# Layer-norm roots on ScalarE instead of GpSimd in a gated cross-attention and MLP block

**Profile.** How to read it: one execution, slowest core, us unless ns; L and a number is a source line. 1 busy time by engine, 2 the same in 40 slices (tenths; PEclk the granted TensorE clock), 3 DMA queues, 4 the chain that set the end, 5 groups by cost and what they waited for, 6 DMA issues and landing times.

```text
span 59.4 us, 1621 instructions
## 1 busy us (share of the span) xinstructions
PE 54.9 (92%) x508; PEld 45.7 (77%) x508; DVE 52.0 (87%) x219; ACT 49.0 (82%) x136; POOL 43.2 (73%) x88
## 2 busy tenths in 40 slices
PE   3999999999999899999999999999999999999900
PEld 3989854886979678979986999999699878487800
DVE  4888679999999999999999999999999998929730
ACT  0830477999999999999999999999999999979500
POOL 4987799799999999959989689907829749840000
PEclk9999999999999999999999999999999999999998
DMA  0799999999999400000110004000401304050434
GB/s 0 192 285 342 358 400 419 411 419 413 424 410 413 158 14 6 0 0 11 54 34 0 0 0 171 11 0 11 177 0 55 121 0 177 0 188 11 166 121 144
DMA packets 3466, 9.08 MB, mean 153 GB/s; under 512 B 385, under 2 KB 1026, under 8 KB 3458
## 3 DMA queue, kind: packets, MB, share of 16 engines
q1 hardware_dynamic: 3312, 8.85, 39.6%
q10 hardware_dynamic: 146, 0.13, 0.7%
HBM read 6.88 MB, written 2.10 MB: 151 GB/s over the span
## 4 chain that ended last, share of the span: by engine, by line
PE 47%; DVE 20%; ACT 13%; DMA 7%; POOL 4%; issue 2%; SPq 1%; DVEq 1%
PE bank_O L573 11%; PE bank_H L547 10%; DVE st L679 8%; PE bank_A L511 7%; DMA feed_sb<-in_feed 7%; ACT pr L636 5%; PE bank_A L502 5%; PE bank_S L493 5%; POOL rs L389 4%; DVE sc L723 3%; PE bank_O L561 3%; DVE feed_sb L737 3%; ACT h L661 3%; PE bank_H L531 3%; ACT prT L643 2%; PE bank_T L468 2%
## 5 line engine op out<-in xcount | busy, mean ns | idle before, releaser
L389 POOL TENSOR_TENSOR rs<-ve,half 128x4 f32<-128x4 f32 (+1 forms) x18 | 16.9, 942 | 7.6 <-DVE nm L684 7.3
L661 ACT ACTIVATE h<-bank_H,fb_q 128x512 int8<-128x512 f32 (+1 forms) x26 | 15.7, 661 | 0.0
L402 POOL TENSOR_SCALAR xq<-feed_sb,nm,rs 128x128 int8<-128x128 f32 x29 | 12.8, 457 | 0.6
L636 ACT ACTIVATE pr<-sc,mn 128x120 f32<-128x120 f32 x32 | 12.3, 393 | 0.4 <-DVE mn L723 0.4
L679 DVE BATCH_NORM_STATS2 st<-feed_sb 128x6 f32<-128x256 f32 x32 | 12.2, 417 | 0.2
L547 PE MATMUL bank_H<-xqT,w_q 128*128 128x512 bf16 (+1 forms) x34 | 10.9, 360 | 0.0
L493 PE MATMUL bank_S<-kpT,xaT 128*128 128x120 f32 x64 | 9.8, 279 | 0.0
L394 POOL TENSOR_SCALAR xn<-feed_sb,nm,rs 128x128 f32<-128x128 f32 x21 | 9.4, 455 | 0.4
L511 PEld LDWEIGHTS bank_A<-feed_sb,prT 120*128 120x128 f32 x64 | 8.4, 191 | 1.4 <-ACT prT L643 0.8
L737 DVE SCALAR_TENSOR_TENSOR feed_sb<-bank_A,rec,feed_sb 128x128 f32<-128x128 f32 x32 | 9.1, 341 | 0.4 <-PE bank_A L511 0.3
L493 PEld LDWEIGHTS bank_S<-kpT,xaT 128*128 128x128 f32 x64 | 8.6, 191 | 1.0 <-issue 0.7
(11 more groups left out here) (83 smaller groups left out, 90.9 us busy)
## 6 DMA issues: line engine op xcount, KB each, us to landing
feed_sb<-in_feed SPq DMA_DIRECT2D x3, 752.0 KB, 9.7
out_y<-y_sb SPq DMA_DIRECT2D x7, 256.0 KB, 2.0
feed_sb<-in_feed SPq DMA_DIRECT2D x2, 496.0 KB, 9.5
feed_sb<-in_feed SPq DMA_DIRECT2D x1, 624.0 KB, 11.9
feed_sb<-in_feed SPq DMA_DIRECT2D x1, 514.0 KB, 6.6
feed_sb<-in_feed SPq DMA_DIRECT2D x2, 256.0 KB, 4.5
feed_sb<-in_feed SPq DMA_DIRECT2D x1, 512.0 KB, 8.5
feed_sb<-in_feed SPq DMA_DIRECT2D x1, 504.0 KB, 14.4
```

The lines of the kernel that those rows point to most:

```text
L389: nc.gpsimd.tensor_tensor(rs[:, cols], ve[:, cols], half[:, 0:cols.stop - cols.start], ALU.pow).then_inc(rs_done, 1)
L402: nc.gpsimd.tensor_scalar(low_byte(xq16[g % RING], tile(t)), x_of(t), nm2[:, t:t + 1], root_of(2, t), ALU.add, ALU.mult).then_inc(xq_pool, 1)
L636: nc.scalar.activation(pr[p % PR_RING][:, t % 2, :], sc[p % PR_RING][:, t % 2, :], ACT.Exp, scale=-1.0, bias=mn[:, t:t + 1], accum_out=den ...
L661: nc.scalar.activation(low_byte(h16[g % RING], hcols(c, g)), hidden_ps(c, g), ACT.Relu, bias=fb1_q[:, c:c + 1]).then_inc(h_act[c], 1)
```

**Old kernel.**

| what | before |
|---|---|
| time, median of 3 runs | 61.41 us (61.0 to 61.49) |
| time of the profiled execution | 61.27 us |
| its span | 59.4 us |
| mean granted TensorE clock | 0.995 of full speed |
| PE busy | 54.9 us (92%), 508 matmuls |
| DVE busy | 52.0 us (87%), 219 instructions |
| ACT busy | 49.0 us (82%), 136 instructions |
| POOL busy | 43.2 us (73%), 88 instructions |
| POOL's 18 roots (line 389) | 16.9 us |
| chain that ended last | PE 47%, DVE 20%, ACT 13%, DMA 7%, POOL 4% |

**Computes.**

```python
def layernorm(x): return (x - mean(x)) / sqrt(var(x) + 1e-5)
def proj(x):      return (x @ W1.T + b1) @ W2.T + b2

q, k = proj(layernorm(x)), proj(ctx)
x = x + tanh(g_xattn) * (softmax(q @ k.T / sqrt(128) + mask) @ ctx)
h = relu(Q8(Q8(layernorm(x)) @ Q8(w1).T + Q8(b1)))
x = x + tanh(g_ffn) * (h @ Q8(w2).T + Q8(b2))
```

**Change tried.** The root of a norm becomes exp(-0.5 * ln(scale * var + eps)), as two dependent operations on ScalarE, reading VectorE's statistics directly; VectorE's preparing operation goes. The gates' tanh becomes 1 - 2 / (1 + exp(2g)), with the exponential on ScalarE and the rest on VectorE. The logarithm and the exponential are in one table, which is loaded at the start. One of the byte fills moves from VectorE to ScalarE, `XN`, `XQ` and `RELU` assign tiles and chunks anew (hidden chunks on ScalarE: 26 before, 20 after), `FILLERS` goes from 32 matmuls to 61, and all of `DUE` has new numbers (two lines of it are shown).

```diff
-HBYTES_DVE = 2
+HBYTES_DVE = 1
+HBYTES_POOL = 2
...
-XN = 'PPPPVPVVVVPPPVPVPVVPPPVPPPPPPVPP'
-XQ = 'PPPPPPPPVPPPPPPPPPPPVPPPPPVPPPPP'
-RELU = ['VAAA', 'AAAV', 'AVAV', 'AAVA', 'AAVA', 'AAAA', 'AAVA', 'AAVA', 'VVAA']
+XN = 'VPVVPPVPVVPPPVPPPVPPPPPPVPVPPPPP'
+XQ = 'PPPPPPPPVPPPPPPPPPPPPPPPPPVPPPPP'
+RELU = ['AVVV', 'AVAV', 'AVVA', 'VAVV', 'AAVA', 'AAVA', 'AAVA', 'VAVA', 'AAVA']
...
+GATE_ON = 'ACT'
+ROOTS_ON = 'ACT'
...
-FILLERS = [26, 4, 2]
+FILLERS = [18, 10, 11, 16, 6]
...
+    roots=[10, 30, 100, 150, 190, 200, 240, 310, 330, 400, 470, 480, 580, 600, 670, 770, 830, 880],
-    roots=[30, 60, 100, 110, 160, 190, 200, 240, 260, 350, 360, 410, 480, 520, 560, 600, 650, 690],
...
+            if ROOTS_ON == "ACT":
+                nc.gpsimd.memset(eps_sb[:, 0:1], EPS).then_inc(eps_up, 1)
+                nc.gpsimd.memset(eps_sb[:, 1:2], EPS * ACT_SCALE ** -2).then_inc(eps_up, 1)
...
+            def wait_mean(norm, g):
+
+                if ROOTS_ON == "ACT":
+                    pool.wait_ge(ve1_done if norm == 1 else ve2_done, g + 1)
+
             def normalise_pool(t):
                 wait_root(pool, 1, GROUP[t // 2])
+                wait_mean(1, GROUP[t // 2])
                 nc.gpsimd.tensor_scalar(xn[:, t * D:(t + 1) * D], x_of(t), nm1[:, t:t + 1], root_of(1, t),
                                         ALU.add, ALU.mult).then_inc(xn_pool, 1)
             def quantise_pool(t):
                 g = GROUP[t // 2]
                 wait_root(pool, 2, g)
+                wait_mean(2, g)
...
-                     roots=(roots, [1] * len(ROOTS)),
+                     roots=(roots, [ROOTS_ON == "POOL"] * len(ROOTS)),
...
+            if ROOTS_ON == "ACT":
+
+                nc.scalar.preload_act_table_set("natural_log_exp_and_others")
             nc.scalar.activation(warm[:, :], half[:, 0:1], ACT.Exp)
+            for i in range(HBYTES_DVE + HBYTES_POOL, RING):
+                words = h16[i][:, :].bitcast(F32)
+                nc.scalar.activation(words, half[:, 0:1].to_broadcast([P, words.shape[1]]), ACT.Copy, scale=0.0,
+                                     bias=BYTE_PAIR).then_inc(bytes_act, 1)
...
             def gate():
                 act.wait_ge(gate_mm, 1)
+                if ROOTS_ON == "ACT":
+                    nc.scalar.activation(eg[:, :], bank_S[:, 0:2], ACT.Exp, scale=2.0).then_inc(gated, 1)
+                    return
                 nc.scalar.activation(tg[:, :], bank_S[:, 0:2], ACT.Tanh).then_inc(gated, 1)
                 act.wait_ge(gated, 1)
...
+            def roots_act(b):
+                (norm, g), = ROOTS[b]
+                st, st_done, scale = ((st1, st1_done, 1.0), (st2, st2_done, ACT_SCALE))[norm - 1]
+                lo, hi = 3 * START[g], 3 * START[g + 1]
+                act.wait_ge(st_done, FIRST[g + 1])
+                if b == 0:
+                    act.wait_ge(eps_up, 2)
+                nc.scalar.activation(ve[:, root_cols(norm, g)], st[:, lo + 2:hi:3], ACT.Ln, scale=scale ** -2 / D,
+                                     bias=eps_sb[:, norm - 1:norm]).then_inc(ln_done, 1)
+                act.wait_ge(ln_done, b + 1)
+                nc.scalar.activation(rs[:, root_cols(norm, g)], ve[:, root_cols(norm, g)], ACT.Exp,
+                                     scale=-0.5).then_inc(rs_done, 1)
...
             def copy_probsT(g):
                 act.wait_ge(pT_ready, FIRST[g + 1])
+                if GATE_ON == "DVE":
+                    nc.scalar.copy(prT[g % RING][:, cols(g)], bank_A[0:K, cols(g)]).then_inc(pT_out, 1)
+                    return
                 if g == 0:
-                    act.wait_ge(gated, 1)
+                    act.wait_ge(tanh_up, 1) if ROOTS_ON == "ACT" else act.wait_ge(gated, 1)
                 nc.scalar.activation(prT[g % RING][:, cols(g)], bank_A[0:K, cols(g)], ACT.Copy,
                                      scale=tg[0:K, 0:1]).then_inc(pT_out, 1)
...
-                nc.vector.tensor_scalar(ve[:, root_cols(norm, g)], st[:, lo + 2:hi:3], scale ** -2 / D, EPS * scale ** -2,
-                                        ALU.mult, ALU.add).then_inc(ve_done, 1)
+                if ROOTS_ON == "POOL":
+                    nc.vector.tensor_scalar(ve[:, root_cols(norm, g)], st[:, lo + 2:hi:3], scale ** -2 / D,
+                                            EPS * scale ** -2, ALU.mult, ALU.add).then_inc(ve_done, 1)
                 nc.vector.tensor_scalar(nm[:, of(g, 1)], st[:, lo + 1:hi:3], -1.0, None, ALU.mult).then_inc(ve_done, 1)
...
+            def gate_dve():
+
+                dve.wait_ge(gated, 1)
+                nc.vector.tensor_scalar(eg1[:, :], eg[:, :], 1.0, None, ALU.add).then_inc(gate_cp, 1)
+                dve.wait_ge(gate_cp, 1)
+                nc.vector.reciprocal(eg2[:, :], eg1[:, :]).then_inc(gate_cp, 1)
+                dve.wait_ge(gate_cp, 2)
+                nc.vector.tensor_scalar(tg[:, :], eg2[:, :], -2.0, 1.0, ALU.mult, ALU.add).then_inc(tanh_up, 1)
+                unit = 1.0 / (ACT_SCALE * W_SCALE)
+                nc.vector.tensor_scalar(tg_out[:, :], eg2[:, 1:2], -2.0 * unit, unit, ALU.mult, ALU.add).then_inc(tg_out_up, 1)
```

More of the change, by code:

```diff
@@ L49 @@
     fold_mm2=[20],
[L50 to L76, removed]
@@ L77 @@
-    copy_base=[220],
[L78 to L83, removed]
-    fold_cp1=[20],
-    fold_cp2=[40],
-    normalise_dve=[0, 0, 0, 0, 50, 0, 90, 110, 120, 130, 0, 0, 0, 140, 0, 210, 0, 220, 310, 0, 0, 0, 430, 0, 0, 0, 0, 0, 0, 580, 0, 0],
@@ L87 @@
[L87 to L94, removed]
@@ L95 @@
-    relu_dve3=[0, 550, 650, 0, 0, 0, 0, 0, 0],
-    relu_dve1=[0, 0, 620, 0, 0, 0, 0, 0, 930],
-    relu_dve2=[0, 0, 0, 700, 790, 0, 890, 910, 0],
-    constants=[10],
-    fill_bytes=[20],
-    roots=[30, 60, 100, 110, 160, 190, 200, 240, 260, 350, 360, 410, 480, 520, 560, 600, 650, 690],
-    normalise_pool=[40, 50, 70, 80, 0, 90, 0, 0, 0, 0, 120, 130, 150, 0, 170, 0, 180, 0, 0, 230, 250, 270, 0, 320, 330, 340, 400, 420, 470, 0, 540, 550],
-    widen_weights=[140],
-    quantise_pool=[210, 220, 280, 290, 300, 310, 370, 380, 0, 390, 430, 440, 450, 460, 490, 500, 510, 530, 570, 580, 0, 590, 610, 620, 630, 640, 0, 660, 670, 680, 700, 710],
+    transpose_x=[30, 70, 140, 190, 310, 480, 590, 800, 1080],
@@ new lines @@
+    spread_gates=[40],
+    keep_warm1=[45],
+    project_keys=[50, 60, 110, 150, 240, 380, 540, 700, 960],
+    scores=[80, 90, 100, 160, 210, 250, 260, 390, 400, 550, 580, 710, 740, 900, 980, 1130],
+    keep_warm2=[85],
+    transpose_probs=[120, 170, 180, 280, 290, 410, 420, 560, 570, 720, 730, 920, 930, 1090, 1100, 1230],
+    keep_warm3=[125],
+    attend=[130, 220, 230, 360, 370, 490, 510, 630, 640, 790, 830, 1000, 1010, 1140, 1150, 1270],
+    keep_warm4=[155],
+    fold_base=[200],
+    transpose_xq=[270, 460, 610, 770, 880, 1110, 1240, 1350, 1430],
@@ new lines @@
+    out_base=[300, 600, 810, 940, 1120, 1250, 1370, 1490, 1560],
+    hidden0=[320, 500, 660, 820, 970, 1170, 1280, 1380, 1470],
+    hidden1=[330, 520, 670, 890, 990, 1210, 1320, 1440, 1480],
+    hidden2=[340, 530, 690, 910, 1050, 1220, 1340, 1450, 1500],
+    hidden3=[350, 620, 780, 950, 1070, 1260, 1360, 1460, 1510],
+    mlp_out1=[430, 650, 870, 1040, 1180, 1290, 1400, 1540, 1600],
+    mlp_out2=[440, 750, 850, 1020, 1200, 1310, 1410, 1530, 1590],
+    mlp_out0=[450, 760, 840, 1030, 1190, 1300, 1390, 1520, 1580],
@@ new lines @@
+    mlp_out3=[470, 680, 860, 1060, 1160, 1330, 1420, 1550, 1570],
+    roots=[10, 30, 100, 150, 190, 200, 240, 310, 330, 400, 470, 480, 580, 600, 670, 770, 830, 880],
+    copy_ident=[20],
+    gate=[40],
+    copy_xT=[50, 90, 170, 230, 320, 410, 510, 610, 730],
+    copy_keys=[60, 80, 160, 250, 280, 370, 440, 560, 680],
+    negate_mask=[70],
+    exponentials=[110, 140, 180, 260, 270, 340, 350, 420, 430, 520, 530, 620, 630, 700, 710, 780],
+    scale_weights=[120],
+    copy_probsT=[130, 210, 300, 380, 460, 550, 660, 740, 810],
@@ new lines @@
+    copy_base=[220],
+    copy_xqT=[290, 390, 490, 570, 650, 760, 820, 870, 900],
+    relu0=[360, 450, 540, 0, 690, 790, 850, 0, 930],
+    relu2=[0, 500, 0, 0, 0, 0, 0, 0, 0],
+    relu3=[0, 0, 590, 0, 750, 840, 890, 920, 940],
+    relu1=[0, 0, 0, 640, 720, 800, 860, 910, 950],
+    stats1=[10, 40, 80, 100, 170, 190, 240, 360, 450],
+    fold_cp1=[20],
+    normalise_dve=[30, 0, 60, 70, 0, 0, 120, 0, 140, 160, 0, 0, 0, 220, 0, 0, 0, 250, 0, 0, 0, 0, 0, 0, 490, 0, 590, 0, 0, 0, 0, 0],
+    fold_cp2=[50],
@@ new lines @@
+    row_maxima=[90, 150, 180, 260, 280, 330, 340, 440, 460, 530, 570, 620, 640, 750, 760, 830],
+    reciprocals=[110, 230, 320, 430, 510, 660, 730, 800, 860],
+    gate_dve=[130],
+    residual=[200, 290, 300, 370, 380, 470, 480, 560, 580, 680, 690, 770, 780, 840, 850, 900],
+    stats2=[210, 310, 410, 520, 610, 710, 820, 880, 920],
+    split_base=[270],
+    relu_dve1=[350, 540, 600, 0, 0, 0, 0, 0, 0],
+    relu_dve2=[390, 0, 650, 740, 810, 890, 940, 970, 980],
+    relu_dve3=[400, 550, 0, 720, 0, 0, 0, 0, 0],
@@ new lines @@
```

(38 more changed lines are left out.)

**Forecast.** The prediction took no engine to have much room from 10 us on, with an early chain of waits through two GpSimd roots; 61.4 - 1.3 + 0.5 gave about 60.6 us, range 58.9 to 62.8 us.

**Effect.** New time over old: 1.031, so slower.

The changed kernel took 63.13 us (63.09 to 63.91, four runs), the kernel before 61.45 us (61.0 to 61.95): 1.031 times as long (95% interval 1.026 to 1.036). It is slower by 1.7 us.

What follows compares the result with a forecast made beforehand.

Steps and rivals of the forecast that it cites:

- A root takes 0.36 to 0.40 us of ScalarE's list: ScalarE: each of 18 roots, a logarithm and an exponential, takes 0.40 us or 0.36 us; 7.2 or 6.5 us in all.
- ScalarE's net load: ScalarE: roots added, six ReLU chunks (3.5 us) removed, net 3.0 us more plus a fill; about 1.7 us left after idle time.
- 0.5 us of that on the path: ScalarE after 10 us: of about 1.7 us left, part hides behind PE's backlog of matmuls; 0.5 us lengthens the path.
- 1.3 us saved on the early path by two shorter roots: Early chain of waits: two GpSimd roots of 1.03 and 1.05 us become 0.40 us each, saving 1.3 us.
- Fillers run where TensorE waits anyway: TensorE: the longer fillers should run where it waits anyway; no time was added for them.
- The way to the other side, ScalarE sets the end at 63.5 us: ScalarE, already full, sets the end: the whole 3.0 us stays, about 63.5 us; slower by over 1% had chance 0.29.

**Why the prediction was wrong.**

The prediction was 60.6 us (58.9 to 62.8), faster; measured were 63.13 us. The main cause of the slowdown is the new plan of the engines' lists, that is the new order and assignment with the gates and fills: with every root left out, and nobody waiting for one, the changed kernel still takes 63.25 us, against 61.64 us for the kernel before beside it. The roots have a price of their own in the old order, where ScalarE's list has no room for them. The roots and gates alone, moved to ScalarE there, make 67.0 us out of 61.5 us; 18 pairs of operations in that list, which nobody reads, make 65.9 us out of 61.6 us. The two prices do not add up. The rest of the change (new order, ReLU chunks moved to VectorE, fillers) takes 3.9 of these 5.5 us back (67.0 to 63.1 us), and in that plan leaving out half or all of the roots' work gains 0.7 us at most (62.4 and 63.25 us for 63.13 us).

- **The new order of the steps.** This is the step that failed: the prediction priced the operations that move, but gave the new numbers of all lists no term. With no root in it the new plan lags the kernel before by 1.5 us at the first group's probabilities, and it ends 1.6 us later (63.25 for 61.64 us).
- **A root takes 0.36 to 0.40 us of ScalarE's list.** Nearly right: 0.43 us (21.98 to 22.41 us), 7.7 us for 18. The logarithm is the longer of the two operations, 0.30 us on average, where an exponential on the same statistics without an operand for its bias took 0.21 us. The Trainium skill, "ScalarE: Activation LUTs", section "What ACT_TABLE_LOAD costs", says that each pointer operand of a column adds about 93 ns to such an operation; the 0.09 us between these two agree with it. The two differ in their function as well.
- **ScalarE's net load.** Right in size: busy time rose from 49.0 to 52.6 us, and after 10 us from 44.7 to 46.5 us, so by 1.8 us, where 1.7 us were forecast. In part this is luck, since the roots took 1.2 us more of the list than the 6.5 us that went into the forecast.
- **0.5 us of that on the path.** The reason failed in the old order. The prediction took the backlog of TensorE's matmuls as room behind which ScalarE's work could hide. In the kernel before there was none: the pairs that nobody reads brought 3.6 us more of ScalarE's busy time after 10 us and 0.8 us of waiting, and 4.3 us more of time. It is not what put this time wrong, though: leaving out all roots takes 5.3 us off ScalarE's busy time in the changed kernel and nothing off its time; the chain of waits then goes through TensorE's list instead.
- **1.3 us saved on the early path by two shorter roots.** This failed too. The copy of group 1's transposed input starts 1.3 us earlier (9.00 for 10.30 us), that of group 2 already 1.0 us later (14.43 for 13.39 us), and group 0's transposed probabilities are copied 1.5 us later (12.35 for 10.81 us). A short operation is no short latency in a full list: for group 3, statistics to root took 3.5 us on ScalarE and 1.4 us on GpSimd, which had idle time. But this wait is not what lost the gain, since without any root these copies still start at 14.13 and 12.32 us. In TensorE's new list the scores of group 1 stand ahead of group 0's transposed probabilities, 1.1 us of work that stood behind them before.
- **Fillers run where TensorE waits anyway.** It held: with 32 in place of 61 the kernel took 63.41 us.
- **The way to the other side, ScalarE sets the end at 63.5 us.** Near in time, but by luck: the 3.0 us that it leaves standing make 64.4 us on top of 61.4 us, not 63.5 us, and the mechanism is only half of it. It holds for the roots in the old order. In the changed kernel ScalarE does not set the end by itself: without the 18 logarithms it took 62.41 us, without any root 63.25 us, without roots and additional fillers 63.28 us.

What holds the changed kernel is thus its plan. With the roots gone, the chain is TensorE's list almost without a gap to 47.5 us, and the last group's probabilities are copied at 49.45 us, against 47.96 us before; the end follows 11.4 us later in both. From group 3's transposed probabilities to group 6's, that list holds two hidden products, four output products and the transpositions of one input and of one group's quantised rows more than before, and one score step less, by a count in the two tables `DUE`. Products and quantised rows take 0.22 us each in the chain, an input or a score step 0.44 us, so 1.5 us in all. That matches the growth of the delay from group 3 (0.8 us) to group 6 (2.3 us), but the link is only argued: TensorE's order was not changed alone, and which part of the new plan wins the 3.9 us back was not tried either. Giving the six ReLU chunks back to ScalarE, with no roots, made a stall at 40 us and 65.0 us, and moved nothing before it, so VectorE's list is not seen to be the limit; that stall was ScalarE's, which was full again with these chunks.

**What to carry to other kernels.**

Before work is moved, put work of the same length that nobody reads into the receiving engine's list: 18 such pairs, 4.3 us more of time, showed here at once that ScalarE had no room, which its busy share of 82% did not. In an in-order list the latency of a moved step is its place in the list, not its duration. Where a move and a new order come together, taking the moved work away later shows little (63.25 us without the roots, 63.13 us with them): judge the move in the old order, and the plan by itself.

**What was not expected of the hardware.**

- Of two dependent operations on 4 columns the later one doesn't hide the earlier: the pair keeps ScalarE for 0.34 us with two exponentials and 0.43 us with a logarithm first, though the next, independent operation starts 0.11 us after the pair's last one.
- From the last group's probability copy to the end of the span it was 11.3 to 12.0 us in all eleven kernels, from 59.4 to 64.9 us of span, whatever was moved ahead of it.
